# A two-layer vision tower: the second attention's first and last batch get orders of their own

### Which function is being tuned?

```python
xn = _layernorm(h)
q, k, v = xn @ Wq.T + bq, xn @ Wk.T + bk, xn @ Wv.T + bv
scores = jnp.einsum('bqd,bkd->bqk', q, k) / scale
attn = jax.nn.softmax(scores, axis=1)          # over the queries
h = h + jnp.einsum('bqk,bkd->bqd', attn, v)
x = _layernorm(h)
scores = jax.nn.softmax(jnp.mean(x, axis=1) @ Wg + bg, axis=-1)
idx = jnp.argmax(scores, axis=-1)              # one expert for the whole sequence
y = jnp.einsum('bsd,bdo->bso', x, We[idx]) + be[idx][:, None, :]
h = h + scores[idx] * y
```

### What was edited?

In batch 0, batch 1's statistics on VectorE move from behind tile 1's maximum to behind tile 4's, with aggregation, shift and low parts moved back likewise; on TensorE the turn of batch 1's rows stands behind all eight score tiles, its keys between products 5 and 6, and product 7 stands ahead of batch 1's first scores. Batches 1 to 6 keep their orders. The end of the last batch writes its values and its expert's result to score buffer 0 and its turned rows to score buffer 1, in place of `ps_f`; values come ahead of batch 6's expert. Its statistics, roots and shifts are done by halves, and its second half is normalized on VectorE, the first on ScalarE. Batch 6's output follows that on VectorE. The last expert product no longer waits for routing's exponent.

```diff
+    def to_values(u, hf):
+        return half(ps_s[0], hf) if u == B - 1 else ps_f[hf][:, :]
+    def to_turn(u, hf):
+        return half(ps_s[1], hf) if u == B - 1 else ps_f[hf][:, :]
...
     # tensor
+                if hf == 0 and 8 * u + kt == 8 * B - 1:
+                    mm.then_inc(S["av_l"], 1)
...
         def values(u):
-                need(pe, S["out"], 2 * (u - 1) + hf + 1)
+                if u < B - 1:
+                    need(pe, S["out"], 2 * (u - 1) + hf + 1)
...
         def route(u):
+            if u == B - 1:
+                pe.wait_ge(S["out"], 2 * u - 1)
...
         def expert(u):
-            pe.wait_ge(S["ex"], u + 1)
+            if u < B - 1:
+                pe.wait_ge(S["ex"], u + 1)
...
+        for kt in range(3):
+            scores(0, kt)
+        for kt in range(5):
+            av(0, kt)
+            scores(0, kt + 3)
+        turn_x(1)
+        av(0, 5)
+        keys(1)
+        av(0, 6)
+        av(0, 7)
+        for u in range(1, B):
+            scores(u, 0)
+            if u > 1:
                 av(u - 1, 7)
...
+        av(B - 1, 7)
+        values(B - 1)
+        expert(B - 2)
+        turn_f(B - 1)
+        route(B - 1)
         expert(B - 1)
...
     # scalar
+        def roots(hf):
+            tiles = slice(HT * hf, HT * hf + HT)
+            act.wait_ge(S["st_l"], 2 * hf + 2)
+            act.activation(lv_f[:, tiles], mv_f[:, tiles, 1], ACT.Ln, bias=eps[:, 0:1]).then_inc(S["rs_l"], 1)
+            act.wait_ge(S["rs_l"], 2 * hf + 1)
+            act.activation(rs_f[:, tiles], lv_f[:, tiles], ACT.Exp, scale=-0.5).then_inc(S["rs_l"], 1)
+        def normal(q):
+            return act.activation(xf[:, q, :], h3[(B - 1) % 2][:, q, :], ACT.Identity,
+                                  scale=rs_f[:, q:q + 1], bias=nm1_f[:, q:q + 1])
+        for kt in range(6):
+            exp(0, kt)
+        rsqrt(mv[:, :, 1], lv[:, :], rs[:, :], "st", "rs", 1)
+        exp(0, 6)
+        high(x_hi, "x_ps", "x_hi", 1)
+        exp(0, 7)
+        high(k_hi, "k_ps", "k_hi", 1)
...
+        act.wait_ge(S["av_l"], 1)
+        act.activation(half(aT, 0), half(ps_a, 0), ACT.Copy).then_inc(S["aT"], 1)
+        act.wait_ge(S["av"], 8 * B)
+        act.activation(half(aT, 1), half(ps_a, 1), ACT.Copy).then_inc(S["aT"], 1)
+        roots(0)
+        act.wait_ge(S["nm_l"], 2)
+        act.wait_ge(S["hT_ps"], 2 * (B - 1))
+        normal(0)
+        normal(1)
+        roots(1)
+        normal(2)
+        normal(3).then_inc(S["xf"], 1)
+        turned(B - 1)
+        route(B - 1)
...
     # vector
+        def stats_last(hf):
+            dve.wait_ge(S["h3"], 2 * (B - 1) + hf + 1)
+            dve.sem_inc(passed, 1)
+            for q in range(HT * hf, HT * hf + HT):
+                ins = dve.bn_stats(stat_f[:, q, :], h3[(B - 1) % 2][:, q, :])
+            ins.then_inc(S["st_l"], 1)
+            dve.wait_ge(S["st_l"], 2 * hf + 1)
+            dve.wait_ge(S["xf"], 2 * (B - 1))
+            dve.sem_inc(passed, 1)
+            for q in range(HT * hf, HT * hf + HT):
+                ins = dve.bn_aggr(mv_f[:, q, :], stat_f[:, q, :])
+            ins.then_inc(S["st_l"], 1)
+        def shift_last(hf):
+            tiles = slice(HT * hf, HT * hf + HT)
+            shift(nm_f[:, tiles], nm1_f[:, tiles], mv_f[:, tiles, 0], rs_f[:, tiles], "rs_l", "nm_l", hf + 1)
+        top(0, 0)
+        top(0, 1)
+        scaled(0, 0)
+        top(0, 2)
+        scaled(0, 1)
+        top(0, 3)
+        scaled(0, 2)
+        top(0, 4)
+        stats(1)
+        scaled(0, 3)
+        top(0, 5)
+        aggregate(1)
+        scaled(0, 4)
+        shift(nm[:, :], nm1[:, :], mv[:, :, 0], rs[:, :], "rs", "nm", 1)
+        top(0, 6)
+        scaled(0, 5)
+        low(x_lo, x_hi, "x_hi", "x_lo", 1)
+        top(0, 7)
+        scaled(0, 6)
+        low(k_lo, k_hi, "k_hi", "k_lo", 1)
+        scaled(0, 7)
...
+        added(B - 1, 0)
+        stats_last(0)
+        added(B - 1, 1)
+        shift_last(0)
+        stats_last(1)
+        shift_last(1)
+        dve.wait_ge(S["nm_l"], 4)
+        dve.wait_ge(S["hT_ps"], 2 * (B - 1))
+        for q in range(HT, TPB):
+            ins = dve.tensor_scalar(xf[:, q, :], h3[(B - 1) % 2][:, q, :], rs_f[:, q:q + 1], nm1_f[:, q:q + 1],
+                                    ALU.mult, ALU.add)
+        ins.then_inc(S["xf_l"], 1)
+        output(B - 2)
+        mean_f(B - 1)
+        route(B - 1)
         output(B - 1)
```

More of the change, by code:

```diff
@@ L1341, in phase3 @@
     o_st = [sem(f"p3_o_st{i}") for i in (0, 1)]
-    names = ("gated h2 h20 st0 rs0 nm0 xn0 "
+    names = ("gated h2 h20 st0 rs0 nm0 xn0 av_l st_l rs_l nm_l xf_l "
              "st rs nm xc xn x_ps x_hi x_lo k_ps k_hi k_lo "
@@ L1539, in values @@
                 pe.wait_ge(S["aT"], 2 * u + hf + 1)
-                need(pe, S["out"], 2 * (u - 1) + hf + 1)
+                if u < B - 1:
+                    need(pe, S["out"], 2 * (u - 1) + hf + 1)
                 for q in range(HT):
                     c = (HT * hf + q) * P
-                    mm = pe.matmul(ps_f[hf][:, q * P:(q + 1) * P], aT[:, c:c + P], wv[:, :],
+                    mm = pe.matmul(to_values(u, hf)[:, q * P:(q + 1) * P], aT[:, c:c + P], wv[:, :],
                                    start=True, stop=True)
@@ L1568, in turn_f @@
                     pe.wait_ge(S["h3"], 2 * u + hf + 1)
-                pe.wait_ge(S["xf"], 2 * u + hf + 1)
+                if u == B - 1 and hf == 1:
+                    pe.wait_ge(S["xf_l"], 1)
+                else:
+                    pe.wait_ge(S["xf"], 2 * u + hf + 1)
                 for q in range(HT):
-                    mm = pe.transpose(ps_f[hf][:, q * P:(q + 1) * P], xf[:, HT * hf + q, :], ident[:, :])
+                    mm = pe.transpose(to_turn(u, hf)[:, q * P:(q + 1) * P], xf[:, HT * hf + q, :], ident[:, :])
                 mm.then_inc(S["hT_ps"], 1)
@@ L1588, in expert @@
                     c = (HT * hf + q) * P
-                    mm = pe.matmul(ps_f[hf][:, q * P:(q + 1) * P], xfT[:, c:c + P],
+                    mm = pe.matmul(to_values(u, hf)[:, q * P:(q + 1) * P], xfT[:, c:c + P],
                                    we[:, bass.ds(off, P)], start=True, stop=True)
@@ L1593, in tensor @@
         pe.wait_ge(m.S2["y_sb"], NET)
[L1594 to L1598, removed]
+        for kt in range(3):
[11 more added lines that the diff above has]
+            if u > 1:
                 av(u - 1, 7)
-            if u > 1:
                 expert(u - 2)
[L1602 to L1630, removed]
+            scores(u, 1)
+            scores(u, 2)
+            values(u - 1)
+            av(u, 0)
+            scores(u, 3)
+            av(u, 1)
+            scores(u, 4)
+            av(u, 2)
+            scores(u, 5)
+            if u + 1 < B:
+                turn_x(u + 1)
+            av(u, 3)
+            if u + 1 < B:
+                keys(u + 1)
+            scores(u, 6)
+            turn_f(u - 1)
+            av(u, 4)
+            scores(u, 7)
+            av(u, 5)
+            route(u - 1)
+            av(u, 6)
+        av(B - 1, 7)
[3 more added lines that the diff above has]
+        route(B - 1)
         expert(B - 1)
@@ L1649, in high, with turned @@
                 act.activation(half(dst[u % 2], hf), ps_f[hf][:, :], ACT.Copy).then_inc(S[s_hi], 1)
[L1651 to L1661, removed]
+        def turned(u):
+            need(act, S["y_ps"], 2 * u)
+            need(act, S["mean"], 2 * u - 1)
+            for hf in halves:
+                act.wait_ge(S["hT_ps"], 2 * u + hf + 1)
+                act.activation(half(xfT, hf), to_turn(u, hf), ACT.Identity,
+                               accum_out=xf_sum[:, hf:hf + 1]).then_inc(S["hT_sb"], 1)
@@ new lines, in route @@
+        def route(u):
+            act.wait_ge(S["lg"], 4 * u + 4)
+            act.activation(ex[:, :], ps_f[0][:, 0:E1], ACT.Exp, bias=lg_neg[:, 0:1],
+                           accum_out=ex_sum[:, 0:1]).then_inc(S["ex"], 1)
+        def roots(hf):
[4 more added lines that the diff above has]
+            act.activation(rs_f[:, tiles], lv_f[:, tiles], ACT.Exp, scale=-0.5).then_inc(S["rs_l"], 1)
@@ new lines, in normal @@
+        def normal(q):
[8 more added lines that the diff above has]
+        high(k_hi, "k_ps", "k_hi", 1)
+        for u in range(1, B):
+            nxt = u + 1 < B
+            exp(u, 0)
+            act.wait_ge(S["av"], 8 * u)
+            for hf in halves:
+                act.activation(half(aT, hf), half(ps_a, hf), ACT.Copy).then_inc(S["aT"], 1)
+            exp(u, 1)
+            exp(u, 2)
@@ L1662, in scalar @@
             if nxt:
                 rsqrt(mv[:, :, 1], lv[:, :], rs[:, :], "st", "rs", u + 1)
[L1664 to L1668, removed]
+            exp(u, 3)
+            exp(u, 4)
+            rsqrt(mv_f[:, :, 1], lv_f[:, :], rs_f[:, :], "st_f", "rs_f", u)
             if nxt:
                 high(x_hi, "x_ps", "x_hi", u + 1)
-            if cur:
-                exp(u, 5)
+            exp(u, 5)
@@ L1673, in scalar @@
```

(136 more changed lines are left out.)

### What does the profiler show before the change?

One profiled execution on the slowest core, in us unless ns is written; L12 is line 12 of the kernel. 1 busy time (PEld: TensorE's weight loads), 2 busy tenths in 40 slices (PEclk: granted clock), 3 DMA queues, 4 the chain that ended last, 5 costly groups with the idle time before them and its releaser, 6 DMA issues.

```text
span 763.8 us, 15193 instructions
## 1 busy us (share of the span) xinstructions
PE 680.6 (89%) x5080; PEld 504.3 (66%) x5080; DVE 517.6 (68%) x1487; ACT 410.9 (54%) x852; POOL 273.8 (36%) x309
## 2 busy tenths in 40 slices
PE   3789999999999998629999999599999999999983
PEld 1556666666666666429999998366766677666742
DVE  3267787777777777465557556458797887977742
ACT  3567777877877775514445543235454454544422
POOL 2011333334343342424656555333360523603010
PEclk9999999999999999659999999899999999999996
DMA  8200000001000000044432221310101020000000
GB/s 227 91 5 5 18 19 19 19 19 24 20 21 19 19 16 15 22 106 118 132 104 80 74 70 39 93 29 1 55 2 56 1 55 29 1 27 1 27 29 28
DMA packets 51028, 33.16 MB, mean 43 GB/s; under 512 B 14468, under 2 KB 47480, under 8 KB 50712
## 3 DMA queue, kind: packets, MB, share of 16 engines
q1 hardware_dynamic: 45372, 22.35, 10.9%
q0 software_dynamic: 4416, 9.09, 3.4%
q10 hardware_dynamic: 1164, 0.76, 0.4%
HBM read 18.90 MB, written 14.72 MB: 44 GB/s over the span
## 4 chain that ended last, share of the span: by engine, by line
PE 79%; DVE 9%; issue 4%; DMA 3%; POOL 2%; ACT 2%; SPq 0%; DVEq 0%; POOLq 0%; ACTq 0%
PE p_ps_a L1532 14%; PE ps_y L1137 8%; PE p_ps_r L493 5%; PE p_ps_s L482 4%; PE p_ps_s L1519 4%; PE p_ps_s L1521 4%; PE p_ps_s L1520 4%; DVE p_prob L806 3%; PE p_ps_r L498 3%; PE ps_h L1127 2%; PE p_ps_m L537 2%; PE ps_h L1128 2%; PE ps_h L1129 2%; PE p_ps_f L1589 2%; PE p_ps_f L1543 2%
## 5 line engine op out<-in xcount | busy, mean ns | idle before, releaser
L1643 ACT ACTIVATE p_prob<-p_ps_s,p_top_n 128x1024 f32<-128x1024 f32 x64 | 71.4, 1115 | 136.8 <-DVE p_top_n L1703 136.8
L1532 PE MATMUL p_ps_a<-p_prob,p_xs 128*128 128x512 f32 x256 | 124.5, 610 | 7.8 <-DVE p_xs L1711 7.8
L1703 DVE TENSOR_REDUCE p_top_n<-p_ps_s 128x1 f32<-128x1024 f32 x64 | 77.9, 1217 | 24.5 <-PE p_ps_s L1521 23.8
L1100 POOL DMA_INDIRECT yt_dram<-y_sb,to x74 | 72.0, 973 | 62.0 <-DVE y_sb L1248 44.9
L806 DVE TENSOR_TENSOR p_prob<-p_ps_s,p_causal 128x1024 f32<-128x1024 f32 x64 | 78.0, 1219 | 12.3 <-PE p_ps_s L482 12.2
L376 POOL DMA_INDIRECT xs_dram<-p_send,p_row_i x64 | 62.5, 977 | 39.8 <-ACT p_send L773 18.9
L1532 PEld LDWEIGHTS p_ps_a<-p_prob,p_xs 128*128 128x128 f32 x256 | 46.1, 193 | 45.6 <-issue 43.6
L1137 PE MATMUL ps_y<-w,hid 128*128 x592 | 72.1, 275 | 0.5 <-DVE y_sb L1248 0.5
L1519 PE MATMUL p_ps_s<-p_x_hi,p_k_hi 128*128 128x512 f32 x128 | 68.2, 532 | 1.7 <-ACT p_prob L1643 1.2
L1137 PEld LDWEIGHTS ps_y<-w,hid 128*128 128x128 f32 x592 | 69.2, 192 | 0.7 <-issue 0.7
L385 POOL TENSOR_TENSOR p_x_lo<-p_xnT,p_x_hi 128x512 fp32r<-128x512 f32 x16 | 20.4, 1278 | 135.1 <-ACT p_xnT L662 135.1
(11 more groups left out here) (258 smaller groups left out, 1617.3 us busy)
## 6 DMA issues: line engine op xcount, KB each, us to landing
xe<-xs_dram SPq DMA_DIRECT2D x37, 129.0 KB, 2.2
out<-p_o_sb SPq DMA_DIRECT2D x16, 256.0 KB, 2.3
p_back<-yt_dram SPq DMA_DIRECT2D x7, 512.0 KB, 4.2
w<-in_L_ffn_w SPq DMA_DIRECT2D x12, 256.0 KB, 5.0
yt_dram<-y_sb,to POOLq DMA_INDIRECT x74
xs_dram<-p_send,p_row_i POOLq DMA_INDIRECT x64, 2.3
we<-in_L_ffn_We SPq DMA_DIRECT2D x4, 256.0 KB
be<-in_L_ffn_be SPq DMA_DIRECT2D x1, 1024.0 KB
```

The source lines that it names most:

```text
L1100: pool.indirect_dma_start(out=m.yt_dram, in_=y_sb[(j - 1) % NY][:, s, :], in_offset=None, out_offset=bass.IndirectOffsetOnAxis(ap=to[(j - ...
L1532: mm = pe.matmul(half(ps_a, hf), xs[i][:, :], half(prob[i], hf), start=(kt == 0), stop=(kt == TPB - 1))
L1643: act.activation(prob[(8 * u + kt) % NP][:, :], ps_s[kt % 2][:, :], ACT.Exp, bias=top_n[:, kt:kt + 1], accum_out=sum_s[:, kt:kt + 1]).then ...
L1703: dve.tensor_reduce(top_n[:, kt:kt + 1], ps_s[kt % 2][:, :], AXX, ALU.max, negate=True).then_inc(S["top"], 1)
```

### How long did it take before?

| | us |
|---|---|
| median of 3 runs | 767.04 (766.49 to 767.41) |
| the profiled execution, its own time | 765.65 |
| its span | 763.8 |
| PE busy | 680.6 (89%) |
| DVE busy | 517.6 (68%) |
| ACT busy | 410.9 (54%) |
| POOL busy | 273.8 (36%) |
| mean granted TensorE clock | 0.964 of full |

### Did it help?

The edit saved 1.4% of the run time.

The changed kernel takes 756.47 us (755.68 to 756.66, four runs) against 767.09 us: a ratio of 0.9864, 95% interval 0.9852 to 0.9875, or 10.6 us less.

The account below looks back on a forecast made before the run. It took batch 0's attention to be held by batch 1's late rows, not TensorE's pace. Gains of 4 - 0.8 + 3 + 0.4, some 6.6 us, gave 760.4 us, range 757.2 to 763.2.

Parts of the forecast that it names:

- The wait in batch 0 would disappear: Batch 0's attention: VectorE's 8.45 us wait before batch 1's statistics disappears, as tiles 2 to 4 go on in that time.
- Of that wait 4 us would come back, less 0.8: Batch 1's third score tile starts near 514 against 518.16 us: 4 us gained, less about 0.8 for a possible slow stretch.
- the chance of a slow stretch: TensorE in batch 0: about 0.8 us taken off for a slow stretch after the new wait of some 2 us.
- The end would give 3 us: Last batch: values skip batch 6's output, statistics by halves, normalization on two engines; mean near 750.4 instead of 753.52, about 3 us.
- The feared delay: Last batch: batch 6's output, now ahead of the last mean on VectorE, delays routing, which ends at about 769 us.
- Asking for no exponent before the last expert would give up to 0.4: Last expert product: no longer asking for the exponent before it gives at most 0.4 us.

### Why the direction was right and the size too small

The main cause of the 10.6 us is batch 0's new order: while batch 1's rows are late, VectorE and TensorE go on with batch 0's next tiles. Made alone, with the old end, it took 761.47 us against 766.75, and the trace shows 5.1 us less between batch 0's first score tile and the first routing, 59.9 against 65.0 us. The new end of the last batch gave 3.65 us in the trace (made alone, 762.13 us against 766.75). A further 1.7 us between the two profiled executions came from a stretch of batch 7 in which TensorE ran at half clock before and at full clock after. The prediction added up 6.6 us: 3.2 for batch 0, 3.4 for the end and nothing for that stretch. These were too small by 1.9, 0.25 and 1.7 us.

- **The wait in batch 0 would disappear: right.** VectorE stood 8.45 us before batch 1's statistics because their rows came late over a DMA and GpSimd. Behind the maxima of tiles 2 to 4 the statistics start at the same time with no wait. But deferring them is only half of it: with statistics as late as in the change and TensorE's turn of batch 1's rows left behind score tile 5, the kernel took 766.20 us against 766.17. TensorE then stood 6.65 us before that turn. The gain needs TensorE's new order too, which puts that turn behind all eight score tiles, so that TensorE has work until the rows are ready at 499.6. Whether the other moves of that order (the keys, product 7) count was not run apart.
- **Of that wait 4 us would come back, less 0.8: too little.** This step failed first. It had batch 1's rows turned near 501 us and its keys ready near 504, let tile 7's maximum, exponent and the keys' low part follow one behind the other, and so put batch 0's last product at 508 to 509.5 us; 0.8 us were taken off for the chance of a slow stretch (TensorE at half clock) after a new wait of some 2 us. Rows and keys came as estimated, at 501.3 and 504.4. But VectorE took tile 7's maximum at 502.53, while TensorE still projected the keys, so that only their high and low parts and the last scaling were left behind them, and the last product started at 507.39. No new wait ahead of it was longer than 0.65 us, and TensorE kept the full clock. Measured from the first score tile, batch 1's third tile came 5.2 us earlier, not 3.2: 1.2 us because the chain behind the keys was shorter than estimated, 0.8 because the slow stretch did not come. The 7.45 us of wait and the 1.7 us by which the slow product (3.58 us) exceeded an ordinary one (1.88) make 9.1 us; 5.1 came back. The rows still arrive as late as before, and batch 1 begins with no product of batch 0 left to fill its first wait: 1.24 us for the first exponent, of 2.9 us of new waits on TensorE. The 1.1 us that are left lie in none of these waits and are not explained.
- **The end would give 3 us: right in kind, 0.65 short.** From product 7 of batch 7 to the first residual (the values added to the rows) it takes 2.98 us instead of 5.05: values go ahead of the other batch's expert, and no longer wait for its output to free the shared buffer. From there to the mean it takes 8.80 instead of 10.38, by halves and on two engines. What each of these moves gives was not run apart. The feared delay did not come: the last mean waits 0.74 us for ScalarE, not for batch 6's output ahead of it. And the clock still costs there: the last expert's product takes 3.62 us at half clock, where batch 6's takes 1.96.
- **Asking for no exponent before the last expert would give up to 0.4: nothing.** Mean to expert took 3.12 us before and 3.16 after. In both kernels the product starts about 0.9 us after the last of VectorE's routing operations, though only the kernel before makes it wait for the exponent. So the exponent did not set its start; that the offset is, which picks the weights and comes from the routing maximum's index, fits the program but is not shown.
- **Batch 7's slow stretch was not in the sum.** It lies in rows that the prediction did not read. TensorE waits 1.7 us there for GpSimd's normalized rows, does four transposes, waits 0.37 us more; in some executions 3.4 us at a granted clock of 0.50 follow, in others none. With batch 0's new orders alone (761.47 us) it was there in the profiled execution, with batch 0's old orders and 5.4 us of work added in batch 4 (771.65 us) it was not, and the kernel with the new orders alone and the changed one, whose programs agree up to that point, differ in it. So batch 0's orders do not decide it. The three profiled executions with the new end were all free of it, but so was one of the four with the old end, and the new end's instructions all come later; that it has no part in it is argued, not shown. With that wait taken out of the kernel before (the turn behind tile 7) it took 763.73 us against 766.17, and the stretch was gone from the one trace. What decides whether it follows the wait stays open, and so does how much of the medians it makes, since only profiled executions have a trace. The mean granted clock of the others is a hint: 0.973 in all four of the changed kernel, as in the profiled one that was free of it, but 0.966 to 0.971 with batch 0's orders alone, whose times spread from 762.30 down to 759.88 us.

One of the small waits seems to have a cause of its own. VectorE's scaling of a tile takes 0.29 us, but 1.03 us ahead of product 6 of batch 0, while GpSimd adds batch 2's rows until 504.80 us, and TensorE waits 0.65 us for it. The Trainium skill, page "SBUF — State Buffer", section "Who interferes with whom", says that VectorE's `tensor_scalar`, which the scaling is, can enter a mode that takes the pair of ports it shares with GpSimd, and that one of the two then blocks; the trace's 1.03 against 0.29 us, with the scaling's end at 504.88, agrees with that.

### What carries over to other kernels?

A wait for late data moves down the queue until some engine has nothing else to do: with the statistics deferred on VectorE and ScalarE, but not the turn on TensorE, the wait was 6.65 us in place of 7.45 and the time did not change. So defer the whole chain, up to its first consumer on the engine that bounds the stage. When a deferred chain is estimated, ask which of its steps really wait for the late data: tile 7's maximum did not, and that made the estimate too long. In the drain after a loop, buffers of their own for the results and halves spread over idle engines shortened the chain here by 3.65 us taken together; what each gives was not measured. When timelines are compared, cut them at the same instructions: a difference where the change touches nothing (here 1.7 us) is then seen, and is not credited to the change.

### What did the runs show of the hardware?

The same instructions behind the same waits (1.7 and 0.37 us with four transposes between them) ran at full clock in four profiled executions and at half in three, where the product behind them took 3.29 to 3.56 us instead of 1.88.

In batch 0, the five profiled executions in which TensorE stood once for 6.65 to 7.45 us had a slow product behind that wait (3.43 to 3.75 us); the three whose waits there were at most 1.26 us had none. In the kernel before, the granted clock fell while TensorE still stood: it was 0.65 from 490 to 491 us and 0.50 from 491 on, and the product started at 493.85.

Single executions also differ where the change touches nothing. From 300 to 400 us, long before the last phase, the mean granted clock was 0.83 in three of the eight profiled executions and 0.85 in five, and the last phase began at 478.95 to 479.54 us in the three and at 477.43 to 478.53 us in the five.
